# A ternary feed-forward layer that takes its own layernorm in, worked in chunks of 512 tokens with the up projection in two layouts

### What is the reference?

```
absmean(W): gamma = mean(|W|) + 1e-6;  sign(W/gamma) * min(round(|W/gamma|), 1)     # -1, 0 or 1
ternary_ffn(x): h = x @ absmean(W_fc).T          # 128 -> 512
                h = gelu(h)
                h = layernorm(h) * ln_w + ln_b   # over the 512
                return h @ absmean(W_proj).T     # 512 -> 128
x = x + 0.5 * ternary_ffn(layernorm(x))          # layer 0
x = x + decay_attention(layernorm(x))            # layer 1
x = x + 0.5 * ternary_ffn(layernorm(x))          # layer 2, then expert ffn, softmax attention, expert ffn
```

### What was edited?

The separate layernorm ahead of layers 0 and 2 goes, and its work moves into the layer's block, by chunks of 512 tokens. The normalized and turned chunk is split into a high part (`n_hi`, fp32r) and a rest (`n_lo`, fp32r), and each product of the up projection is made by two fp32r matmuls against ternary weights held in fp32r. The up projection is made twice, once with hidden features on the partitions (`hiddenT`, which the down projection reads) and once with tokens on the partitions (`hidden`, for the statistics alone); gelu runs on both. The hidden layer is no longer normalized ahead of the down projection: the weights of that projection take in `ln_w`, the factor 0.5 and the subtraction of the mean, a vector `ffn_shift` takes in `ln_b`, and 1/std multiplies the result at the last addition. All 1/std are made on GpSimd as a power of -0.5. `ternary_phase` gets the work for the changed weights. The four layernorms that stay share their semaphores.

```diff
def ternary_phase(nc, s):
-
...
         @block.gpsimd
         def _(pool):
             pool.memset(ones[:, :], 1.0).then_inc(ones_done, 1)
+            pool.memset(share[:, :], 1.0 / (HB * P)).then_inc(ones_done, 1)
         @block.vector
         def _(dve):
             for n, w in enumerate(weights):
                 dve.tensor_reduce(part[:, n:n + 1], w, AX_X, ALU.add, apply_absolute_value=True).then_inc(part_done, 1)
+            dve.tensor_scalar(half_bias[:, :], s.ffn_ln[:, 1, :], 0.5, None, ALU.mult).then_inc(scaled_done, 1)
             dve.wait_ge(total_done, 1)
-            dve.tensor_scalar(bound[:, 0:2], total[:, :], 1.0 / count, 1e-6, ALU.mult, ALU.add).then_inc(bound_done, 1)
-            dve.wait_ge(bound_done, 1)
-            dve.tensor_scalar(bound[:, 2:4], bound[:, 0:2], -0.5, None, ALU.mult).then_inc(bound_done, 1)
+            dve.tensor_scalar(bound[:, 0:2], total[:, :], 0.5 / count, 0.5e-6, ALU.mult, ALU.add).then_inc(bound_done, 1)
+            dve.tensor_scalar(bound[:, 2:4], total[:, :], -0.5 / count, -0.5e-6, ALU.mult, ALU.add).then_inc(bound_done, 1)
             dve.wait_ge(bound_done, 2)
-            dve.tensor_scalar(bound[:, 0:2], bound[:, 0:2], 0.5, None, ALU.mult).then_inc(bound_done, 1)
-            dve.wait_ge(bound_done, 3)
             for n, w in enumerate(weights):
-                dve.tensor_scalar(above[:, n, :], w, bound[:, n:n + 1], None, ALU.is_gt).then_inc(compared, 1)
                 dve.tensor_scalar(below[:, n, :], w, bound[:, n + 2:n + 3], None, ALU.is_lt).then_inc(compared, 1)
-            dve.wait_ge(compared, 4)
-            for n, w in enumerate(weights):
-                dve.tensor_tensor(w, above[:, n, :], below[:, n, :], ALU.subtract)
+            for n, (to, w) in enumerate(((s.t_fc[:, :], weights[0]), (weights[1], weights[1]))):
+                dve.wait_ge(compared, n + 1)
+                dve.scalar_tensor_tensor(out=to, in0=w, scalar=bound[:, n:n + 1], in1=below[:, n, :],
+                                         op0=ALU.is_gt, op1=ALU.subtract).then_inc(ternary_done, 1)
+            dve.wait_ge(ternary_done, 2)
+            for hb in range(HB):
+                dve.tensor_scalar(scaled[:, hb, :], s.w_proj[:, hb, :], s.ffn_ln[:, 0, hb:hb + 1], 0.5, ALU.mult, ALU.mult)\
+                   .then_inc(scaled_done, 1)
+            dve.wait_ge(scaled_done, 1 + HB)
+            dve.wait_ge(sums_done, 2)
+            dve.tensor_tensor(s.w_proj[:, :, :], scaled[:, :, :], column_mean[:, :].unsqueeze(1).to_broadcast([P, HB, D]),
+                              ALU.subtract)
         @block.tensor
         def _(pe):
-            pe.wait_ge(ones_done, 1)
+            pe.wait_ge(ones_done, 2)
             pe.wait_ge(part_done, 2)
             pe.matmul(total[:, :], ones[:, :], part[:, :], start=True, stop=True).then_inc(total_done, 1)
+            pe.wait_ge(ternary_done, 2)
+            pe.wait_ge(scaled_done, 1)
+            for hb in range(HB):
+                mm = pe.matmul(shift[:, :], half_bias[:, hb:hb + 1].to_broadcast([P, P]), s.w_proj[:, hb, :],
+                               start=(hb == 0), stop=(hb == HB - 1))
+            mm.then_inc(sums_done, 1)
+            for hb in range(HB):
+                pe.wait_ge(scaled_done, 2 + hb)
+                mm = pe.matmul(column_mean[:, :], share[:, :], scaled[:, hb, :], start=(hb == 0), stop=(hb == HB - 1))
+            mm.then_inc(sums_done, 1)
+        @block.scalar
+        def _(act):
+            act.wait_ge(sums_done, 1)
+            act.activation(s.ffn_shift[:, :], shift[:, :], ACT.Copy)
 def ternary_ffn_phase(nc, s, tag):
...
+    HB, RING = 4, 4
+    UNITS = 2 * HB
...
+        stats, moments = sb("stats", [P, 2, NT, 6]), sb("moments", [P, 2, NT, 2])
+        var_eps, rstd, power = sb("var_eps", [P, 2, NT]), sb("rstd", [P, 2, NT]), sb("power", [P, TPC])
+        n_hi, n_lo = sb("n_hi", [P, NC, 512], F32R), sb("n_lo", [P, NC, 512], F32R)
+        hidden, hiddenT = sb("hidden", [P, 2, TPC, 512]), sb("hiddenT", [P, 2, HB, 512])
+        turned, up, down = ps("turned", [P, 2, 512]), ps("up", [P, RING, 512]), ctx.enter_context(nc.psum_tensor(f"{tag}_down", [P, 2, 512], F32))[:, :, 0:D]
...
+        X, H = 0, 1
+        def tiles(c):
+            return range(TPC * c, TPC * c + TPC)
+        @block.gpsimd
+        def _(pool):
+            pool.memset(power[:, :], -0.5).then_inc(power_set, 1)
+            pool.wait_ge(power_set, 1)
+            def invert(which, c, number):
+                at = slice(TPC * c, TPC * c + TPC)
+                pool.wait_ge(moments_done[which], TPC * (c + 1))
+                pool.tensor_scalar(var_eps[:, which, at], moments[:, which, at, 1], LN_EPS, None, ALU.add).then_inc(var_done, 1)
+                pool.wait_ge(var_done, number)
+                pool.tensor_tensor(rstd[:, which, at], var_eps[:, which, at], power[:, :], ALU.pow).then_inc(rstd_done[which], 1)
+            for c in range(NC):
+                invert(X, c, c + 1)
+            for c in range(NC):
+                pool.wait_ge(normed_done, TPC * (c + 1))
+                xc = s.x[:, TPC * c:TPC * c + TPC, :]
+                pool.tensor_tensor(xc, xc, s.ffn_shift[:, :].unsqueeze(1).to_broadcast([P, TPC, D]), ALU.add).then_inc(shifted, 1)
+                invert(H, c, NC + c + 1)
         @block.tensor
         def _(pe):
...
+            def turn(c):
+                if c >= 2:
+                    pe.wait_ge(lo_done, c - 1)
+                for t in tiles(c):
+                    pe.wait_ge(normed_done, t + 1)
+                    mm = pe.transpose(turned[:, c % 2, P * (t % TPC):P * (t % TPC) + P], s.normed[:, t, :], s.ident[:, :])
+                mm.then_inc(turned_done, 1)
+            def go_up(c, u):
+                unit = UNITS * c + u
+                pe.wait_ge(lo_done, c + 1)
+                if unit >= RING:
+                    pe.wait_ge(gelu_done, unit - RING + 1)
+                for part, n in enumerate((n_hi, n_lo)):
+                    if u < HB:
+                        left, right = s.t_fc[:, P * u:P * u + P], n[:, c, :]
+                    else:
+                        left, right = n[:, c, P * (u - HB):P * (u - HB) + P], s.t_fc[:, :]
+                    mm = pe.matmul(up[:, unit % RING, :], left, right, start=(part == 0), stop=(part == 1))
+                mm.then_inc(up_done, 1)
+            def go_down(c, j):
+                pe.wait_ge(gelu_done, UNITS * c + HB)
+                t = TPC * c + j
                 if t >= 2:
...
+                    pe.wait_ge(added, t - 1)
                 for hb in range(HB):
...
+                    mm = pe.matmul(down[:, t % 2, :], hiddenT[:, c % 2, hb, P * j:P * j + P], s.w_proj[:, hb, :],
+                                   start=(hb == 0), stop=(hb == HB - 1))
+                mm.then_inc(down_done, 1)
+            turn(0)
+            for c in range(NC + 1):
                 for j in range(TPC):
...
+                    if c < NC:
+                        go_up(c, 2 * j)
+                        go_up(c, 2 * j + 1)
+                    if c >= 1:
+                        go_down(c - 1, j)
+                    if j == 1 and c + 1 < NC:
+                        turn(c + 1)
         @block.scalar
         def _(act):
...
+            def round_high(c):
+                act.wait_ge(turned_done, c + 1)
+                act.activation(n_hi[:, c, :], turned[:, c % 2, :], ACT.Copy).then_inc(hi_done, 1)
+            round_high(0)
+            for c in range(NC):
+                for u in range(UNITS):
+                    unit = UNITS * c + u
+                    act.wait_ge(up_done, unit + 1)
+                    if c >= 2:
+                        if u < HB:
+                            act.wait_ge(down_done, TPC * (c - 1))
+                        else:
+                            act.wait_ge(stats_done[H], TPC * (c - 2) + u - HB + 1)
+                    to = hiddenT[:, c % 2, u, :] if u < HB else hidden[:, c % 2, u - HB, :]
+                    act.activation(to, up[:, unit % RING, :], ACT.Gelu).then_inc(gelu_done, 1)
+                    if u == HB - 1 and c + 1 < NC:
+                        round_high(c + 1)
         @block.vector
         def _(dve):
...
+            def x_stats(c):
+                for t in tiles(c):
+                    dve.bn_stats(stats[:, X, t, :], s.x[:, t, :]).then_inc(stats_done[X], 1)
+            def combine(which, c):
+                for t in tiles(c):
+                    dve.wait_ge(stats_done[which], t + 1)
+                    dve.bn_aggr(moments[:, which, t, :], stats[:, which, t, :]).then_inc(moments_done[which], 1)
+            def norm(c):
+                dve.wait_ge(rstd_done[X], c + 1)
+                for t in tiles(c):
+                    dve.tensor_scalar(s.normed[:, t, :], s.x[:, t, :], moments[:, X, t, 0:1], rstd[:, X, t:t + 1],
                                       ALU.subtract, ALU.mult).then_inc(normed_done, 1)
...
+            def low_part(c):
+                dve.wait_ge(hi_done, c + 1)
```

(116 more changed lines are left out.)

2 lines of the change are left out of this document (removed).

### What did one profiled run look like?

How to read it: one execution, slowest core, us unless ns; L and a number is a source line. 1 busy time by engine, 2 the same in 40 slices (tenths; PEclk the granted TensorE clock), 3 DMA queues, 4 the chain that set the end, 5 groups by cost and what they waited for, 6 DMA issues and landing times. The chain is left out here.

```text
span 1576.2 us, 30662 instructions
## 1 busy us (share of the span) xinstructions
PE 1351.2 (86%) x10938; PEld 1039.9 (66%) x10938; DVE 851.8 (54%) x2133; ACT 665.2 (42%) x1380; POOL 300.2 (19%) x291
## 2 busy tenths in 40 slices
PE   3759368756799999589999999999999996899997
PEld 1634335426699999356666666666666665799996
DVE  5553758764633333556666666666666655533333
ACT  2324324341344444145555555555555554344443
POOL 0006344100211111132222222222222201011110
PEclk9869669778699999689999999999999998999999
DMA  4000000000000000000000000000000000000001
GB/s 131 0 1 0 1 1 2 1 0 1 14 21 20 20 20 20 7 6 1 6 3 5 2 5 2 5 2 5 2 5 2 1 3 14 9 26 20 20 20 34
DMA packets 14126, 18.10 MB, mean 11 GB/s; under 512 B 2032, under 2 KB 8560, under 8 KB 13936
## 3 DMA queue, kind: packets, MB, share of 16 engines
q1 hardware_dynamic: 14064, 17.27, 3.7%
HBM read 16.22 MB, written 1.05 MB: 11 GB/s over the span
## 5 line engine op out<-in xcount | busy, mean ns | idle before, releaser
L1092 ACT ACTIVATE layer_prob<-layer_score,layer_neg_max 128x1024 f32<-128x1024 f32 (+7 forms) x256 | 189.0, 741 | 278.1 <-DVE layer_neg_max L1152 160.2
L1360 ACT ACTIVATE layer_hidden<-layer_up,layer_weights 128x512 f32<-128x512 f32 x272 | 185.7, 687 | 242.5 <-PE layer_up L1299 242.1
L1442 DVE SCALAR_TENSOR_TENSOR layer_acc<-layer_down,layer_gates,layer_acc 128x128 f32<-128x128 f32 x512 | 144.3, 345 | 257.8 <-PE layer_down L1305 257.8
L1305 PEld LDWEIGHTS layer_down<-layer_weights,layer_hidden 128*128 128x128 f32 x2176 | 266.6, 193 | 19.5 <-issue 8.9
L1305 PE MATMUL layer_down<-layer_weights,layer_hidden 128*128 128x128 f32 x2176 | 267.8, 277 | 8.1 <-DVE layer_acc L1427 8.1
L1001 PE MATMUL layer_turned<-ident,layer_prob 128*128 128x128 f32 x1152 | 177.1, 281 | 19.4 <-ACT layer_probT L1074 18.5
L1069 DVE COPY layer_probT<-layer_turned 128x384 f32<-128x384 f32 (+1 forms) x192 | 93.4, 487 | 158.4 <-PE layer_turned L1001 157.3
L1001 PEld LDWEIGHTS layer_turned<-ident,layer_prob 128*128 128x128 f32 x1152 | 125.5, 141 | 81.0 <-issue 34.1
L938 POOL TENSOR_TENSOR layer_by_sin<-layer_by_sin,rope 128x512 f32<-128x512 f32 x64 | 81.4, 1271 | 467.3 <-DVE layer_by_sin L1136 467.3
L1019 PE MATMUL layer_out<-layer_probT,layer_v 128*64 128x128 f32 x2304 | 154.0, 278 | 12.1 <-ACT layer_probT L1074 7.7
L982 PE MATMUL layer_score<-layer_k,layer_q 64*128 64x512 f32 (+3 forms) x768 | 160.7, 523 | 2.0 <-ACT layer_prob L1092 2.0
(11 more groups left out here) (190 smaller groups left out, 1876.6 us busy)
## 6 DMA issues: line engine op xcount, KB each, us to landing
layer_weights<-in_experts SPq DMA_DIRECT2D x34, 257.0 KB, 2.7
rope<-in_rope SPq DMA_DIRECT2D x1, 2048.0 KB, 8.6
layer_w_in<-in_attn_in SPq DMA_DIRECT2D x8, 128.0 KB, 2.1
out<-x SPq DMA_DIRECT2D x1, 1024.0 KB, 5.1
layer_w_in<-in_attn_in SPq DMA_DIRECT2D x8, 64.0 KB, 1.8
layer_w_out<-in_attn_out SPq DMA_DIRECT2D x8, 64.0 KB, 1.7
maa_w<-in_maa_w SPq DMA_DIRECT2D x1, 320.0 KB, 7.8
mix_w<-in_mix_w SPq DMA_DIRECT2D x1, 320.0 KB, 7.8
```

The lines of the kernel that those rows point to most:

```text
L1092: act.activation(prob[:, n % NPROB, head, 0:P * (i + 1)], score[:, at:at + P * (i + 1)], ACT.Exp, bias=neg_max[:, n, head:head + 1], accum ...
L1305: mm = pe.matmul(down[:, k % 2, P * j:P * j + P], hidden[:, k % 2, m, P * j:P * j + P], weights[:, parity, W2 + P * m:W2 + P * m + P], sta ...
L1360: act.activation(hidden[:, k % 2, m, :], up[:, k % 2, m, :], ACT.Gelu, bias=weights[:, parity, m:m + 1]).then_inc(gelu_done, 1)
L1442: add = dve.scalar_tensor_tensor(out=acc[:, t, :], in0=down[:, k % 2, P * j:P * j + P], scalar=gates[:, bass.ds(i * 2 + (1 + c // NC), 1), t],
```

### How long did it take before?

| what | value |
|---|---|
| median of 3 runs | 1580.97 us (1580.92 to 1581.99) |
| the profiled execution, its own time | 1577.93 us |
| its span in the trace | 1576.2 us |
| TensorE busy, mean granted clock | 1351.2 us (86%), 0.925 |
| VectorE busy | 851.8 us (54%) |
| ScalarE busy | 665.2 us (42%) |
| GpSimd busy | 300.2 us (19%) |
| GpSimd's add of 128x256 elements, mean of one | 700 ns |

### What happened to the run time?

The kernel now needs 3.4% less time.

| what | before | after |
|---|---|---|
| median of 4 runs | 1581.48 us | 1528.11 us (1527.39 to 1529.09) |
| ratio | 1 | 0.9662, 95% interval 0.9645 to 0.9678 |
| the profiled execution, its own time | 1577.93 us | 1527.39 us |
| its span | 1576.2 us | 1525.6 us |
| layer 0, first statistics to last addition | 68.77 us | 40.67 us |

A forecast was written before the change was run, and what follows sets the result against it. No single engine bounded the two layers before; TensorE would afterwards. 40.4 us plus 3 us makes 43.4 us per layer, saving 48 us; less 1.3 us for weights, net 47 us: 1534 us, between 1523 and 1551 us.

The forecast's parts named there:

- its prices of 0.23 us a matmul and 3.74 us a down projection: Changed layers: one fp32r matmul of 512 columns follows another after 0.23 us; a chunk's down projection stays at 3.74 us.
- chains of whole passes: Both ternary layers with their layernorms, before: passes over all tiles, engines waiting on one another, 68.8 and 66.1 us.
- TensorE would bound them afterwards: Steady state of the changed layers, per chunk: TensorE works 8.4 us, ScalarE 5.4 us, VectorE some 6 us.
- the 64 turnings of the hidden layer and their copies: Both ternary layers: the change removes these turnings and their copies out of PSUM, adding a second up projection and gelu.
- 43.4 us per layer, 48 us saved in both: Layers 0 and 2 after the change: 134.9 us together become 86.8 us.
- The bare sum of 40.4 us: Per layer: 5.2 us until the first split chunk, chunks of 5.4, 8.4, 8.4 and 7.5 us, end 5.5 us.
- the 3 us on top: Per layer: 3 us added for hand-overs and a TensorE clock below full at the start.
- 8.4 us for a chunk in the steady state: TensorE per chunk: eight up-projection units 3.7 us, down projection 3.74 us, four turnings about 0.9 us.
- ScalarE paces the first chunk, 5.4 us: First chunk of each layer, without a down projection: ScalarE's eight gelus of 0.60 us and a copy set its time.
- 1.3 us more for the weights: Preparing the ternary weights takes about 1.3 us longer, once.
- Power on GpSimd: 1/std in the layers: the last statistics, GpSimd's power and the additions in series make the end of about 5.5 us.
- the slow case (10 us a call): GpSimd's eight power calls in series bound each layer at 80 us and more, giving about 1610 us.

### Why was the prediction right, and which of its steps missed?

**The main cause: TensorE no longer stops behind the last gelu.** In the kernel before, VectorE had to normalize the hidden tiles before TensorE could turn them and project them down, and VectorE itself waited for the down projection to add its result: 42.8 us of layer 0's 68.8 us lay behind the last gelu, with TensorE idle for 12.7 us of them. The old kernel with the second norm put behind the down projection, and with the separate layernorm, the fp32 up projection and the turnings left as they were, took 1545.98 us instead of 1578.2 us. That is 32.2 us, where the whole change gave 53.4 us; in the two layers it is 32.8 of 53.4 us, and that stretch of layer 0 fell from 42.8 to 23.2 us. Put the other way round, letting each chunk's down projection in the changed kernel wait for 1/std of its hidden layer cost 19.0 us, without any work added. What stays open is how much of the 32.2 us a new order of VectorE's work alone would have given. Of the 12.7 us, 2.61, 2.61 and 2.27 us stand where VectorE does a chunk's addition ahead of the normalization or the copies that TensorE waits for, and the run with the norm moved has another order there as well. Nearly all of the rest lies ahead of the first turnings, which had to wait for the statistics of all tiles, the square root and the first normalizations.

**Of that stretch's gain about half is idle time; the rest is busy time that fell with a higher clock.** TensorE's idle time there went from 42.8 - 30.07 = 12.7 us to 23.2 - 20.95 = 2.25 us, and its busy time from 30.07 to 20.95 us, with 192 and 187 matmul records. The granted clock of the stretch rose from 0.80 to 1.00, and the turnings show the two levels, in the row of one line (shortest, median and longest ns), before:

```profile
L226 PE MATMUL layer_turned<-ident,layer_hidden x64: 272/421/477, 50.4 to 76.0; 128*128 128x128 f32 x64
```

and with the norm behind the projection alone:

```profile
L259 PE MATMUL layer_turned<-ident,layer_hidden x64: 272/273/328, 50.2 to 65.5; 128*128 128x128 f32 x64
```

In the kernel before, TensorE had stood still for 5.18 us ahead of the first turnings, and the granted clock over them (50.3 to 56.9 us) was 0.55; with the norm moved, no matmul of the stretch waited more than 1.1 us, and the median turning took 273 instead of 421 ns. That waits alone can bring the lower level back shows in the changed kernel with the added waits: behind a wait of 2.93 us the down projection took 0.21 us a record instead of 0.13 us. The Trainium skill says in "TensorE: Matmul & The Clock Gate", section "What's actually happening", that "the default state is throttled, and activity releases the throttle"; the trace agrees, with 0.80 and 1.00. The prediction does not name this gain; it lies in its sum all the same, since its prices of 0.23 us a matmul and 3.74 us a down projection come from rows at the higher level.

**What the prediction said, and what came.** It said that the two layers were chains of whole passes with engines waiting for one another, and that TensorE would bound them afterwards. That held: with a plain fp32 up projection in the changed kernel, 12.5 us more matmul time per layer, the layers grew by 11.5 and 10.8 us and the kernel by 20.2 us. It also counted the 64 turnings of the hidden layer and their copies among what the change saves; put back in place of the second up projection, they cost nothing (below). The Trainium skill gives true fp32 four passes through the array ("FP8 and Floating Point Precision", section "TensorE Precision Notes"); here one fp32 product of 512 columns takes 0.86 us and one fp32r matmul 0.23 us, 3.7 times less, which agrees.

- *43.4 us per layer, 48 us saved in both.* They took 40.67 and 40.83 us and saved 53.4 us. The bare sum of 40.4 us was nearly exact by luck, as its errors cancelled: the time until the first up projection and the first chunk took 5.8 and 6.2 us where it had 5.2 and 5.4 us, the next two chunks 7.7 us each where it had 8.4 us, and the rest 13.3 us where it had 13.0 us. So the slow start that the 3 us on top were meant for did come, with 1.4 us, but was made up for by the chunks.
- *8.4 us for a chunk in the steady state.* The second, third and fourth chunk of layer 0 start their up projection at 34.96, 42.61 and 50.32 us, so 7.7 us apart. Two units and a tile's down projection take 1.83 us, close to the prediction's 1.86 us. The mis-sized term is the four turnings, 0.36 us instead of 0.9 us, a figure for which the prediction names no row.
- *ScalarE paces the first chunk, 5.4 us.* This step was wrong. The first eight matmuls of 512 columns follow one another after 0.43 us, the pace of 1.2 GHz, and ScalarE's gelus there wait 0.26 us each for TensorE; the chunk took 6.2 us, paced by TensorE. Between the column mean of the weights, which ended at 21.84 us, and the first of these matmuls at 28.73 us, TensorE had done four turnings and nothing else.
- *1.3 us more for the weights.* This term was mis-sized: layer 0 starts 3.05 us later. Eight new matmuls, 16 records at about 0.24 us, run in series on TensorE, the four of the shift ahead of the four of the column mean, and VectorE, which needs the column mean, waits 3.04 us.
- *Power on GpSimd.* It had no price of its own in the sum. One takes 1.04 us, so the slow case (10 us a call) did not come; VectorE waits for it for 0.53 us at the start of a layer and for 1.47 us at its end, where TensorE's last two tiles then wait 0.94 us for the additions.

The measured gain of 53.4 us lies 6 us above the forecast of 47 us: the layers gave 5.4 us more than forecast and the weights cost 1.7 us more, which makes 50.7 us, the difference of the two profiled spans; the other 2.7 us are the spread between executions.

**What the other parts are worth.** Undone one at a time in the changed kernel: the layernorm apart again cost 6.6 us in the total and 6.1 us in each of the two layers, and plain fp32 cost 20.2 us in the total. The order by chunks is worth about 2 us per layer (all down projections behind all up projections gave 1527.92 us, no change in the total, but layers 2.0 and 2.1 us longer), and the second up projection saves nothing (turning the hidden layer instead gave 1524.62 us, with intervals that overlap, and layers 0.6 and 0.8 us shorter). These parts overlap, and they don't add up to 53.4 us. How much fp32r alone would give in the old kernel was not tried. An estimate from its trace: its gelus came about 0.9 us apart and VectorE's statistics took 0.69 us a tile, so a faster up projection could have saved about 0.2 us a tile, 3 us a layer, far less than the 11 us that it is worth in the changed layer.

### What carries over to other kernels?

A normalization by rows whose result goes through a linear projection can move behind it: fold the mean and the weight into the projection's weights, and multiply by 1/std at the addition. It pays where the engine that multiplies stands in a ring with the engine that normalizes, and it can be priced by the idle time in that stretch, plus the clock that idle time costs (in layer 0 here 10.4 and 9.1 us). Check each further idea against the engine that bounds the new schedule: added matmul time showed there nearly in full (22.3 of 25 us), while another order of the work cost 2 us a layer and a layout that swaps one equal cost for another changed next to nothing.

### What did the runs show of the hardware?

- A wait of 2.9 us ahead of the last 32 down-projection records, in the run in which each chunk waited for 1/std, was followed by a pace of 0.21 us a record instead of 0.13 us; that cost about 32 x 0.08 = 2.7 us more, nearly as much as the wait itself. In layer 2 the same wait was followed by 5.44 / 32 = 0.17 us a record, and behind the waits of 1.99 to 2.67 us earlier in these layers the rows show no such slow pace.
- In the changed layer 0 the view by stretches gives a granted clock of 1.00 although the first matmuls follow one another after 0.43 us, the pace of 1.2 GHz; in layer 2, which starts at the same pace, it gives 0.87. In layer 0 the pace from row to row shows the level, and the view does not.
- The decay attention with the layernorm ahead of it, whose work no run changed, took between 231.4 and 236.5 us in the eight traces. Differences of 2 to 3 us in the total were therefore read from the layers' own stretch.
- GpSimd's power of 128x4 elements takes 1.04 us, more than its 0.70 us for adding 128x256 elements.
